# A batch's final sum on TensorE in three groups of states instead of two, with the silu moved into the middle of a group

## The diff under test

With u the group in which a batch is finished: the final sum is begun in group u - 1 (the expert sum in state 2, xn in state 4, the bias in state 6) and no longer in state 1 of group u. The gathered rows come in at states 2 and 4 of group u, before at 1 and 2. In group u + 1 x is put into the bank at state 2 and the product turned back at state 4, before both at state 1. Silu moves from the end of ScalarE's group u to its state 5 of group u + 1, the copy of the result from state 2 to state 6 of group u + 2, GpSimd's product from state 5 to state 7. The loads of a final sum are issued a group earlier.

```diff
-                if isinstance(u, int) and u + 1 in FINAL_OF:
-                    load_final(FINAL_OF[u + 1])
...
                 load_c(b, g, 1, tb)
+                if isinstance(u, int) and u + 2 in FINAL_OF:
+                    load_final(FINAL_OF[u + 2])
...
-                        if u in FINAL_OF and i == 5:
+                        if u in FINAL_OF and i == 7:
                             gate_attn(FINAL_OF[u])
...
-                    if not block and i == 2 and u - 2 in FINAL_OF:
+                    if not block and i == 5 and u - 1 in FINAL_OF:
+                        silu_of(FINAL_OF[u - 1], block_ps[:])
+                    if not block and i == 6 and u - 2 in FINAL_OF:
                         copy_result(FINAL_OF[u - 2], block_ps)
...
                 hidden_tiles(u, g, block)
-                if not block and u in FINAL_OF:
-                    silu_of(FINAL_OF[u], block_ps[:])
...
-            def add_xn_b2(bank, xn):
-
+            def add_xn(bank, xn):
                 mm(bank[:], ident[:], xn, start=False, stop=False, skip_group_check=True)
+
+            def add_b2(bank):
                 mm(bank[:], b2_sb[:], gates_in[:], start=False, stop=False, skip_group_check=True)
...
             def begin_final(f):
                 if f:
                     pe.wait_ge(s["result_ready"], f)
+                else:
+                    pe.wait_ge(s["block_evicted"], NBLK + 1)
                 pe.wait_ge(s["final_loaded"], 16 * N_FINAL * (f + 1))
                 mm(block_ps[:], ident[:], ffn_in, start=True, stop=False, skip_group_check=True)
-                add_xn_b2(block_ps, xn_final)
-
-            def turn_back(f, bank):
+
+            def open_result(f, bank):
                 pe.wait_ge(s["product_s_g_ready"], f + 1)
                 mm(bank[:], ident[:], x_in.rearrange("p j c -> p (j c)"), start=True, stop=False, skip_group_check=True)
+
+            def turn_back(f, bank):
                 for j in range(TPB):
...
-                        if u in FINAL_OF and i == 1:
-                            begin_final(FINAL_OF[u])
-                            add_rows(FINAL_OF[u], 0, block_ps)
-                        if u in FINAL_OF and i == 2:
-                            add_rows(FINAL_OF[u], 1, block_ps)
-                        if u - 1 in FINAL_OF and i == 1:
+
+                        if u + 1 in FINAL_OF and i == 2:
+                            begin_final(FINAL_OF[u + 1])
+                        if u + 1 in FINAL_OF and i == 4:
+                            add_xn(block_ps, xn_final)
+                        if u + 1 in FINAL_OF and i == 6:
+                            add_b2(block_ps)
+                        if u in FINAL_OF and i in (2, 4):
+                            add_rows(FINAL_OF[u], i // 2 - 1, block_ps)
+                        if u - 1 in FINAL_OF and i == 2:
+                            open_result(FINAL_OF[u - 1], block_ps)
+                        if u - 1 in FINAL_OF and i == 4:
                             turn_back(FINAL_OF[u - 1], block_ps)
```

More of the change, by code:

```diff
@@ L1556, in group @@
                             pe.wait_ge(s["xn_loaded"], 16 * NB)
-                            add_xn_b2(ffn_ps, xn_in[:, odd, :])
+                            add_xn(ffn_ps, xn_in[:, odd, :])
+                            add_b2(ffn_ps)
                         if u == NB * E - 1 and i in (3, 4):
@@ L1599, in _ @@
             pe.wait_ge(s["final_loaded"], 16 * N_FINAL * (NB - 1) + 16)
+            open_result(NB - 1, hid_ps)
             turn_back(NB - 1, hid_ps)
```

## The program it belongs to

```python
xn = _layernorm(x, axis=-1)
s = attn(xn, ...)               # norm, projection, conv, silu, then per channel d (256) and state n (64):
                                #   state = state * exp(dt * A) + (dt * x) * B ; y += state * C
                                # y = (y + x * D) * silu(z) ; s = xn + y @ Wout
g = _silu(ffn(xn, ...))         # xn + two shared experts + the top 2 of 8 routed experts, each
                                #   gelu(xn @ W1 + b1) @ W2 + b2, weighted by their gates
x = x + s * g
```

## Where the time went without the edit

| | before |
|---|---|
| median of 3 runs | 1833.13 us (1832.91 to 1833.4) |
| profiled execution | 1835.35 us, span in the trace 1833.4 us |
| VectorE (DVE) busy | 1651.5 us, 90% of the span |
| TensorE (PE) busy | 1576.0 us, 86% |
| GpSimd (POOL) busy | 1439.9 us, 79% |
| ScalarE (ACT) busy | 1396.1 us, 76% |

### Its profile

How to read it: one execution, slowest core, us unless ns; L and a number is a source line. 1 busy time by engine, 2 the same in 40 slices (tenths; PEclk the granted TensorE clock), 3 DMA queues, 4 the chain that set the end, 5 groups by cost and what they waited for, 6 DMA issues and landing times. The chain is left out here.

```text
span 1833.4 us, 43669 instructions
## 1 busy us (share of the span) xinstructions
PE 1576.0 (86%) x13460; PEld 821.8 (45%) x13460; DVE 1651.5 (90%) x1785; ACT 1396.1 (76%) x2600; POOL 1439.9 (79%) x718
## 2 busy tenths in 40 slices
PE   1777648999999999999999999988989889898888
PEld 1543324444544444444444444444444444444444
DVE  6799549999999999999999999999999898999987
ACT  3477748888788878887888888888879687797872
POOL 1026547888888988888888888888898798988876
PEclk9698769999999999999999999999999999999999
DMA  8435565656766766567656766665565554655533
GB/s 238 146 126 189 169 169 118 143 134 163 168 139 138 167 170 138 137 152 177 142 137 138 186 153 138 141 150 130 106 132 143 133 127 98 144 121 122 136 78 77
DMA packets 208967, 261.82 MB, mean 143 GB/s; under 512 B 26802, under 2 KB 104892, under 8 KB 208700
## 3 DMA queue, kind: packets, MB, share of 16 engines
q1 hardware_dynamic: 204772, 252.04, 57.6%
q0 software_dynamic: 4096, 8.40, 1.5%
HBM read 216.32 MB, written 43.79 MB: 142 GB/s over the span
## 5 line engine op out<-in xcount | busy, mean ns | idle before, releaser
L704 POOL TENSOR_TENSOR arena<-arena 128x1024 f32<-128x1024 f32 x512 | 1201.3, 2361 | 217.2 <-DVE arena L1222 175.2
L1222 DVE TENSOR_TENSOR_SCAN arena<-arena,ps 128x512 f32<-128x512 f32 x944 | 1084.6, 1202 | 68.0 <-POOL arena L704 30.5
L944 ACT ACTIVATE arena<-arena,neg_A 128x512 f32<-128x512 f32 (+1 forms) x944 | 628.3, 713 | 65.7 <-DVE arena L1222 64.3
L1400 PE MATMUL ps<-arena 128*64 128x128 f32 x6912 | 470.9, 281 | 132.9 <-DVE arena L1222 105.8
L1414 PE MATMUL ps<-arena,ident 64*64 64x512 f32 x4096 | 559.2, 618 | 1.7 <-POOL arena L704 1.6
L1400 PEld LDWEIGHTS ps<-arena 128*64 128x64 f32 x6912 | 375.7, 138 | 357.9 <-DVE arena L1222 184.0
L1204 DVE TENSOR_TENSOR ps<-arena,ps 128x512 f32<-128x512 f32 x512 | 325.4, 681 | 35.6 <-PE ps L1386 31.7
L950 ACT ACTIVATE arena<-ident,b_turned 128x128 f32<-128x128 f32 x864 | 273.1, 388 | 0.0
L1414 PEld LDWEIGHTS ps<-arena,ident 64*64 64x64 f32 x4096 | 107.9, 132 | 164.0 <-issue 157.1
L671 POOL DMA_INDIRECT x_rms_by_expert<-arena,slots x64 | 70.0, 1093 | 132.9 <-DVE slots L1157 92.1
L887 ACT ACTIVATE arena<-ps,arena 128x256 f32<-128x256 f32 x160 | 67.0, 470 | 115.3 <-PE ps L1481 115.3
(11 more groups left out here) (173 smaller groups left out, 1091.7 us busy)
## 6 DMA issues: line engine op xcount, KB each, us to landing
arena<-c_scratch SPq DMA_DIRECT2D x128, 1024.0 KB, 8.6
arena<-w_routed_scaled SPq DMA_DIRECT2D x40, 256.0 KB
arena<-in_L_ffn_W_r_dram SPq DMA_DIRECT2D x40, 256.0 KB
arena<-c_scratch SPq DMA_DIRECT2D x40, 256.0 KB, 3.5
arena<-w_shared_tiles SPq DMA_DIRECT2D x128, 64.0 KB
x_rms_by_expert<-arena SPq DMA_DIRECT2D x1, 5120.0 KB, 27.6
arena<-x_rms_by_expert SPq DMA_DIRECT2D x40, 128.0 KB, 2.6
routed_by_expert<-arena SPq DMA_DIRECT2D x40, 128.0 KB, 8.5
```

Of the source, the lines that this page charges most:

```text
L704: nc.gpsimd.tensor_tensor(products[:, i % RING, :, :], states[:, i % 2, :, :], c_rows[:, i // CG, i % CG, :].unsqueeze(1).broadcast_to((P, ...
L944: nc.scalar.activation(decay[:, 2 * i + h, :], dflat[:, ds(slot + h * L, L)], ACT.Exp, scale=aflat[:, ds(col, 1)]).then_inc(s["decay_ready ...
L1222: vector.tensor_tensor_scan(states[:, i % 2, h, :], decay[:, m, :], ps[bank][:], 0.0, ALU.mult, ALU.add).then_inc(s["scanned"], 1)
L1400: ins = mm(bank[HP * r:HP * r + HP, c * P:(c + 1) * P], u_turned[:, odd, c, h * P + HP * r:h * P + HP * r + HP], diag[:, c, :], start=True ...
```

## A guess before measuring

Where the change acts, VectorE was taken to set the pace, idling mostly for late TensorE broadcasts. Savings of 13.4 + 9 = 22 us less 3 us taken off gave 1833 - 22 + 3 = 1814 us, range 1805 to 1825.

## Timing with the edit

The kernel needs nearly the same time, 0.43% less.

The changed kernel takes 1825.02 us (median of 5 runs, 1823.04 to 1827.91) against 1833.13 us before: a ratio of 0.9957 with a 95% interval of [0.9942, 0.9971]. That is faster by 8.1 us, where 19 us were forecast; 1825.02 lies just outside the range of 1805 to 1825. The profiled execution is one of 1825.02 us, with a span of 1822.9 us.

The account below looks back on a forecast made before the run.

Parts of the forecast that it names:

- gross gain of 22 us: VectorE's idle time before the take-off: 13.4 us from the sums' lumps plus 9 us from silu and the turnings back.
- Its first part: TensorE's lumps at the begin of seven final sums, cut into pieces of about 1.0 us, save 7 x 1.92 = 13.4 us.
- Its second part: ScalarE's silu in mid group finds its sum ready; most waits from late gelus and turnings back go, 9 us.
- the give-back: 3 us taken off for seven further ScalarE table loads of 1.28 us and GpSimd's product standing behind a gather.
- the wait of 5.56 us in the last batch: VectorE's wait after TensorE waited 3.97 us for a late gelu; most was to go, within the 9 us.
- The way to slower: Silu's table loads make the gelu late in seven batches, VectorE stalling 5.56 us each: about 1850 us; slower had chance 0.03.

## Looking back

### Why the prediction was partly right and its sum wrong

The forecast was 1814 us; the kernel took 1825.02 us, from 1833.13 us. What the forecast counted on came: VectorE's waits for a broadcast fell by 21.2 us. What it left out took half of that back: the waits of the scans rose by 10.8 us, 5.44 us of them in a single wait for a weight tile that was issued late.

The gain rests on ScalarE no longer standing still for the sum. Moving silu alone, with GpSimd's product put behind it, gives 1823.89 us. Splitting TensorE's work alone, with silu left at the end of ScalarE's group, gives 1869.21 us, 37 us slower than the kernel before on the same chip. The whole change is no faster than silu alone: on top of it, the split took 11.7 us of waits off the begins of the sums, but it brought the new wait of 5.44 us and made the last batch's wait 4.74 us, where silu alone leaves 1.46 us.

- The prediction counted a gross gain of 22 us from two parts. This held: VectorE's waits for a broadcast fell from 30.0 to 8.8 us, by 21.2.
- Its first part, that seven waits of 1.92 us at the begin of a final sum go because pieces of about one microsecond fit into TensorE's lead, held: six of them are 0.21 us now, the seventh 1.07. With silu moved and the lumps left, all seven waits are still there (six of 1.92 or 1.93, one of 2.53 us).
- Its second part, 9 us from silu no longer stopping ScalarE at the end of a group, held in its size: 9.4 us, with silu moved alone (1833.28 to 1823.89 us in that comparison). The prediction read 48.3 us of waiting for the sums; that is six of them, and with the first one's 6.5 us it is 54.8 us. The mechanism is a chain of queues in order. ScalarE stood still for the sum, so its next group began late, so the gelu of that group was late, so TensorE's second product of the shared expert waited, and behind it the broadcast that VectorE needed. The split alone makes the same chain longer: the sum ends two states later, ScalarE waits 77.1 us for the seven sums, TensorE 40.9 us for the late gelus, and VectorE 34.5 us more than before.
- The step that failed is the give-back. The prediction took off 3 us, for the further table loads and for GpSimd's product behind a gather, and had no term for the loads of the final sum being issued a group earlier. Once, at the end of batch 5, these loads held SyncE's queue for 12.5 us until the sum before was turned back, and the next group's W1 tile stood behind them. TensorE waited 4.00 us for the tile and VectorE 5.44 us. With the tile issued first the wait of TensorE was gone, VectorE's was 1.84 us and the time 1821.47 us. These 3.5 us are borne out by the trace rather than by the times, whose intervals overlap.
- The other step that failed is that most of the wait of 5.56 us in the last batch would go. It stayed at 4.74 us. The change put silu into the group in which ScalarE also makes the last batch's gate diagonals, and made those wait 4.82 us for a sum that ends later. With the diagonals one group later as well the wait was gone and the time 1815.42 us, 1.4 us from the forecast.
- The 3 us that the prediction did take off were about right. GpSimd's product cost six waits of 0.63 or 0.64 us, 3.8 us in all, and no wait of VectorE could be put down to the table loads alone. With this product also moved off the gather the time was 1813.75 us, a step of 1.7 us that lies within the spread of the runs. That this is the 1814 us forecast is partly luck: without the product's cost the prediction's own sum would be lower.
- The way to slower that the prediction named, silu's table loads making the gelu late in all batches, did not come: TensorE waited for the gelu once, 4.4 us in the last batch. The Trainium skill, page "ScalarE: Activation LUTs", section "What ACT_TABLE_LOAD costs", gives 1283 ns for the load and about 1380 ns more of drain at every switch. The load's 1.28 us agree with this trace; the drain doesn't show: the activation before ends at 1753.14 us, a load begins at 1753.16 us and silu at 1754.45 us, so here a switch costs about 1.3 us, and silu in mid group two of them.

The W1 tile's delay is one of order at its issue. The Trainium skill, page "DMA: Bandwidth & Descriptors", section "Queues, rings and completion order", says that each DMA engine takes the descriptors of a ring in ring order. In this trace the rings did not make the tile late: with 2 MB issued in the 4.1 us before it (1402.33 to 1406.42 us), it landed 7.6 us after its issue, against a median of 7.8 us for such tiles in the whole run.

What stays open is how much of the residue at the end of batch 5 the other early loads cost; the kernel was not run with them later. Nor was it run with silu moved and the diagonals later but without the split, so what the split is worth once its side effects are gone is not measured by itself.

### What to carry to other kernels

When a producer's work is spread over more steps, its end comes later; look first for who stands still in order until that end. Here the spread took 11.7 us of waits off the begins of the sums, and the kernel was still 37 us slower while ScalarE waited for the sum. And a transfer moved forward in an in-order queue, with a wait of its own, delays whatever stood behind it: put what is needed soonest, here one 64 KB tile, ahead of it.

### What the runs showed of the hardware

A wait of TensorE cost more than its length here. After standing for 4.38 us it ran its next product (L1469) in 2.05 us, where the same line took 1.10 us in another group. The view by windows of the changed kernel (stretch, us, then the busy time of TensorE, its weight loads, VectorE, ScalarE and GpSimd, then the granted clock as a share of full speed, the DMA share and GB/s) shows the lower of its two levels, 1.2 GHz, behind the wait and the full 2.4 GHz before it:

```profile
1757.00:1761.00 4.00, 3.79 (x48) 1.91 (x40) 4.00 (x5) 3.99 (x9) 4.00 (x3) 1.00 0.15 31
1765.70:1769.70 4.00, 3.91 (x11) 0.83 (x12) 0.00 (x0) 3.99 (x6) 2.35 (x1) 0.50 0.37 76
```

Behind the other wait, of 4.00 us, the granted clock was 0.55 from 1414 to 1420 us.

And a short wait of an engine that waits for several others can bear the wrong name in the trace: five waits of VectorE put down to ScalarE's decays, 0.63 or 0.64 us each, went away when only GpSimd's order was changed. With the split alone, ScalarE's decays for the first of these scans were done at 1322.07 us, the scan still waited 0.63 us to 1322.77 us, and the trace named GpSimd.
